# Two mixture-of-experts stages: the second layer's weights fetched per tile into a ring of four, in place of a table held whole in SBUF

## The edit

The tables `w2a` and `u2` are gone, and with them their fetches ahead of the stages (the counts that the engines wait for fall by 16). A ring `W2` of four buffers of 256 KB is added to both stages. SyncE fetches the expert's second-layer weights for every tile behind `W1`; into a buffer in use it waits for the result matmuls of the tile four earlier (`s_y`). The fetch counts on the same semaphore as the tile's other weights, and TensorE's wait ahead of a tile's first half asks for all of them. TensorE reads `W2` at fixed addresses, so it loads no expert numbers, and its wait for the biases and tables ahead of the stage is dropped.

```diff
--- before.py
+++ after.py
@@ -826,27 +826,25 @@
 
         ffn = ExitStack()
         sf = alloc(ffn)
-        w2a = sf("w2a", [P, E * F])
         b1a = sf("b1a", [P, E * FT])
         b2a = sf("b2a", [P, E * D])
 
         route(nc, top, chain, bank, a, X, C, V, wr0, br0, mv, st6, var, rstd, tmp, plan_i, expert_i, slots[0], s_fill, 16 * len(fills), keyvals,
-              [(w2a, "w2a"), (b2a, "b2a"), (b1a, "b1a")], s_ffn0)
+              [(b2a, "b2a"), (b1a, "b1a")], s_ffn0)
         expert_sems = ExpertSems(top, nc)
-        experts(nc, expert_sems, chain, bank, 0, X, C, (a["w1a"], w2a, b1a, b2a, None, None), expert_i, slots[0], byrow[0], s_ffn0, 48, None, s_out)
+        experts(nc, expert_sems, chain, bank, 0, X, C, (a["w1a"], a["w2a"], b1a, b2a, None, None), expert_i, slots[0], byrow[0], s_ffn0, 32, None, s_out)
         ffn.close()
         kvx.close()
 
 
         with ExitStack() as ctx1:
             s7 = alloc(ctx1)
-            u2 = s7("u2", [P, E * F])
             c1 = s7("c1", [P, E * FT])
             cg = s7("cg", [P, E * FT])
             c2 = s7("c2", [P, E * D])
             attention(nc, top, chain, bank, a, X, C, V, Kq, VW, wr1, norm, byrow[0], plan_i, cum, expert_i, start_i, slots[1],
-                      [(u2, "w2b"), (c2, "b2b"), (c1, "b1b"), (cg, "bgb")], s_ffn1)
-            experts(nc, expert_sems, chain, bank, 1, X, C, (a["w1b"], u2, c1, c2, a["wgb"], cg), expert_i, slots[1], byrow[1], s_ffn1, 64, out,
+                      [(c2, "b2b"), (c1, "b1b"), (cg, "bgb")], s_ffn1)
+            experts(nc, expert_sems, chain, bank, 1, X, C, (a["w1b"], a["w2b"], c1, c2, a["wgb"], cg), expert_i, slots[1], byrow[1], s_ffn1, 48, out,
                     s_out, start_i)
 
 
@@ -1052,6 +1050,7 @@
         xs = [sb(f"xs{i}", [P, ROW]) for i in range(XS_N)]
         xT = [sb(f"xT{i}", [P, P]) for i in range(2)]
         W1 = [sb(f"W1{i}", [P, F]) for i in range(W_N)]
+        W2 = [sb(f"W2{i}", [P, F]) for i in range(W_N)]
         WG = [sb(f"WG{i}", [P, F]) for i in range(W_N)] if gated else None
         hg = [sb(f"hg{i}", [P, F]) for i in range(2)] if gated else None
         hT = [sb(f"hT{i}", [P, F]) for i in range(2)]
@@ -1099,6 +1098,9 @@
                 if i >= W_N:
                     sp.wait_ge(s_hb, T0 + i - W_N + 1)
                 sp.dma_start(W1[i % W_N][:, :], w1[:, bass.ds(e(i) * F, F)]).then_inc(s_ew[i % W_N], 16)
+                if i >= W_N:
+                    sp.wait_ge(s_y, T0 + i - W_N + 1)
+                sp.dma_start(W2[i % W_N][:, :], w2[:, bass.ds(e(i) * F, F)]).then_inc(s_ew[i % W_N], 16)
 
             for k in range(4):
                 sp.wait_ge(s_sc[k], 16 * (rounds(4, k) + len(range(k, NT, 4))))
@@ -1136,10 +1138,10 @@
                     if i >= 2:
                         pe.wait_ge(s_ra, T0 + i - 1)
                     if gated:
-                        pe.wait_ge(s_ew[i % W_N], 16 * rounds(W_N, i % W_N) + 32 * (i // W_N + 1))
+                        pe.wait_ge(s_ew[i % W_N], 32 * rounds(W_N, i % W_N) + 48 * (i // W_N + 1))
                         hidden(i, WG, BA[i % 2], s_ha, 0, FT)
                     else:
-                        pe.wait_ge(s_ew[i % W_N], 16 * (i // W_N + 1))
+                        pe.wait_ge(s_ew[i % W_N], 32 * (i // W_N + 1))
                         hidden(i, W1, BA[i % 2], s_ha, 0, HALF)
 
             def second_half(i):
@@ -1157,12 +1159,10 @@
                 if i >= 2:
                     pe.wait_ge(s_yb, T0 + i - 1)
                 for t in range(FT):
-                    last = pe.matmul(BY[i % 2][:, 0:D], hT[i % 2][:, t * P:(t + 1) * P], w2[:, bass.ds(e(i) * F + t * D, D)],
+                    last = pe.matmul(BY[i % 2][:, 0:D], hT[i % 2][:, t * P:(t + 1) * P], W2[i % W_N][:, t * D:(t + 1) * D],
                                      start=(t == 0), stop=(t == FT - 1))
                 last.then_inc(s_y, 1)
 
-            e = picks(pe, expert_i, "expert", E - 1, 20, NT - 1)
-            pe.wait_ge(s_w, w_count)
             turn(0)
             first_half(0)
             turn(1)
```

## The program it belongs to

```python
def _L0_ffn_ref(x, Wr, br, W1, b1, W2, b2):          # E=8, H=128, DFF=512
    probs = softmax(xt @ Wr + br)
    gate = max(probs); idx = argmax(probs)
    h1 = maximum(einsum('th,ehf->etf', xt, W1) + b1[:, None, :], 0.0)
    ye = einsum('etf,efh->eth', h1, W2) + b2[:, None, :]
    y = einsum('te,eth->th', one_hot(idx, E), ye) * gate[:, None]

def _L1_ffn_ref(x, router_w, w1_w, w1_b, w2_w, w2_b, wg_w, wg_b):   # K=2
    token_probs, probs_idx = top_k(softmax(x @ router_w.T), K)
    for each expert:
        y = gelu(einsum('bsd,fd->bsf', x, wgw) + wgb)
        h = y * (einsum('bsd,fd->bsf', x, w1w) + w1b)
        out = einsum('bsf,df->bsd', h, w2w) + w2b
        acc = acc + out * g[..., None]
```

## Where the time went without the edit

| | |
|---|---|
| time, median of 3 runs | 752.32 us (751.63 to 754.21) |
| profiled execution | 750.84 us, span 749.0 us |
| PE / PEld busy | 639.1 us (85%) / 538.4 us (72%) |
| DVE / ACT / POOL busy | 433.1 / 326.2 / 190.0 us |
| HBM read / written | 43.75 / 19.89 MB |
| second layer's matmuls (L1160) | x312, 41.5 us, idle before them 1.5 us |
| fetch of `w2a` / `u2`, 2,048 KB each, median from issue to landing | 7.6 / 9.7 us |

### Profiler output for the unedited kernel

How to read it: one execution, slowest core, us unless ns; L and a number is a source line. 1 busy time by engine, 2 the same in 40 slices (tenths; PEclk the granted TensorE clock), 3 DMA queues, 4 the chain that set the end, 5 groups by cost and what they waited for, 6 DMA issues and landing times. The chain is left out here.

```text
span 749.0 us, 14994 instructions
## 1 busy us (share of the span) xinstructions
PE 639.1 (85%) x4452; PEld 538.4 (72%) x4452; DVE 433.1 (58%) x1553; ACT 326.2 (44%) x847; POOL 190.0 (25%) x259
## 2 busy tenths in 40 slices
PE   3948999998939938999999999999999319999990
PEld 2536999895529935777777777777777319999990
DVE  6588333256505645876767676767676614656563
ACT  1643345113623414565555555555555005444440
POOL 0065972110534630000202020202020222434341
PEclk9978999999969977999999999999999759999995
DMA  7089000944026634000000000000000038585835
GB/s 230 22 154 208 6 0 0 186 69 141 29 89 192 196 111 105 1 1 1 16 0 14 0 14 0 14 0 14 0 14 0 15 100 251 168 281 165 289 116 169
DMA packets 67298, 63.35 MB, mean 85 GB/s; under 512 B 18284, under 2 KB 49009, under 8 KB 66992
## 3 DMA queue, kind: packets, MB, share of 16 engines
q1 hardware_dynamic: 63728, 56.39, 28.9%
q0 software_dynamic: 3520, 6.35, 2.5%
HBM read 43.75 MB, written 19.89 MB: 85 GB/s over the span
## 5 line engine op out<-in xcount | busy, mean ns | idle before, releaser
L1452 PEld LDWEIGHTS bank<-wide,t_PT 128*128 128x128 f32 x1024 | 131.7, 192 | 55.0 <-issue 47.5
L1452 PE MATMUL bank<-wide,t_PT 128*128 128x128 f32 x1024 | 136.8, 277 | 3.5 <-DVE X L1683 2.9
L1414 PE MATMUL bank<-wide,t_xq 128*128 128x512 f32 x260 | 135.1, 602 | 0.8 <-POOL t_xq L1379 0.8
L1525 ACT ACTIVATE t_PT<-bank 128x512 f32<-128x512 f32 x128 | 76.4, 597 | 126.8 <-PE bank L1467 126.8
L1544 DVE TENSOR_REDUCE t_nmx<-bank 128x1 f32<-128x512 f32 x130 | 89.5, 689 | 55.9 <-PE bank L1414 51.0
L1499 ACT ACTIVATE t_Pr<-bank,t_nmx 128x512 f32<-128x512 f32 x129 | 88.0, 682 | 4.5 <-DVE t_nmx L1544 4.5
L1268 POOL DMA_INDIRECT byrow<-e_y,e_dst x62 | 60.5, 976 | 91.5 <-DVE e_y L1236 75.4
L1221 DVE SCALAR_TENSOR_TENSOR e_hT<-bank,c,e_hg 128x128 f32<-128x128 f32 x156 | 43.9, 344 | 61.7 <-ACT e_hg L1192 60.0
L1467 PE MATMUL bank<-C,t_Pr 128*128 128x128 f32 x512 | 77.4, 274 | 0.3 <-ACT t_Pr L1499 0.3
L1129 PE MATMUL bank<-e_xT,e_W 128*128 128x128 f32 x496 | 70.7, 282 | 1.2 <-DMA e_W<-in_w1a 1.2
L1391 POOL DMA_INDIRECT slots<-t_rows,plan_i x28 | 27.0, 964 | 169.4 <-DVE plan_i L1671 163.0
(11 more groups left out here) (272 smaller groups left out, 988.2 us busy)
## 6 DMA issues: line engine op xcount, KB each, us to landing
slots<-fill SPq DMA_DIRECT2D x10, 1040.0 KB, 16.0
e_WG<-in_wgb SPq DMA_DIRECT2D x39, 256.0 KB, 3.2
e_W<-in_w1b SPq DMA_DIRECT2D x39, 256.0 KB, 4.0
e_W<-in_w1a SPq DMA_DIRECT2D x23, 256.0 KB, 3.4
e_xs<-slots SPq DMA_DIRECT2D x62, 65.0 KB, 3.0
w2a<-in_w2a SPq DMA_DIRECT2D x1, 2048.0 KB, 7.6
u<-in_w2b SPq DMA_DIRECT2D x1, 2048.0 KB, 9.7
e_back<-byrow SPq DMA_DIRECT2D x4, 512.0 KB, 6.6
```

Source lines behind the costliest of these rows:

```text
L1414: pe.matmul(BS[u % 4][:, :], xq[u // HEADS][:, :], Kq[:, hd, :], start=True, stop=True).then_inc(s_s, 1)
L1452: last = pe.matmul(BO[:, 0:D], PT[u % 2][:, t * P:(t + 1) * P], VW[:, u % HEADS, t, :], start=(t == 0), stop=(t == KT_N - 1))
L1525: act.activation(PT[u % 2][:, :], BT[u % 2][:, :], ACT.Copy).then_inc(s_pt, 1)
```

## Expected

The prediction took TensorE as the limit in both expert stages, busy 10.00 us in 10 us. Its terms, 4+4+5.6+2+1.4-0.5 = +16.5 us over the kernel before, gave 769 us, range 757 to 784.

## Measured

Slower: a run takes 2.8% more time than it did.

The changed kernel takes 774.29 us (median of 4 runs, 769.24 to 776.57) against 751.98 us for the kernel before on the same chips (749.89 to 754.21): ratio 1.0283, 95% interval 1.025 to 1.0316, or 22.3 us more. The profiled execution took 769.24 us with a span of 767.3 us; it is the shortest of its runs, and it is 18.4 us above the profiled execution of the kernel before.

What follows compares the result with a forecast made beforehand.

Steps and rivals of the forecast that it cites:

- Two tile periods of lead and a loop of 2.2 us a tile in the first stage: First stage: W2 fetches of 4.5 to 5 us against 3.9 us of lead make 2.2 us a tile, +4 us.
- One stop of the first stage, 2 us: First stage: a SyncE table load stops its queue, and with one tile period less lead costs +2 us once.
- Full DMA engines cost 4 us in the second stage's steady running: Second stage: added fetches make DMA engines just full, stretching the 5.7 us of lead that otherwise suffice; estimated +4 us.
- The stops of SyncE's table loads in the second stage cost one tile period more, 2.8 us, at each of two tiles: Second stage, tiles 13 and 26: queue stops, nearly hidden by the old lead, cost +2.8 us each, 5.6 us in sum.
- Each start waits for one more fetch, 0.7 us: Start of both expert stages: one more fetch to wait for, +0.7 us, twice, 1.4 us in the sum.
- Gain of 0.5 us from the dropped table fetches and TensorE's own table loads: Ahead of the stages, off the path: removed fetches and table loads were given a gain of 0.5 us.
- The other side, idle DMA share and a lead of two tiles hide it all, 752 us: Both stages: added fetches, landing and stops stay hidden, only removals count, 752 us; chances given: same 0.06, faster 0.04.

## Looking back

### Why the prediction held, and where its terms were off

The forecast was 769 us (757 to 784), slower with a chance of 0.90. The change took the kernel from 752.0 to 774.3 us, 22.3 us slower, where the sum of terms gave 16.5. The direction and the range held; of the terms, some were right, one did not occur and one was missing.

**The main cause.** The second layer's weights, a table that needed no fetch inside the stages, became the last fetch of every tile on an in-order queue, with two tile periods of lead. In the second stage this lead is shorter than the queue's stops and the landing times behind them; in the first, as far as these runs show, the added bytes are the larger part. Both halves of the change were timed alone. With the waits kept and only a quarter of the bytes fetched the kernel took 762.2 us, 10 us over the kernel before; with the bytes fetched on top of the old tables and no wait of TensorE on them it took 764.8 us, 12 us over. With eight buffers, so that the fetch hardly waits for a result, and table loads in batches of 3, so that the queue stops shortly, all the bytes were still moved and the kernel took 755.6 us, 3.6 us over the kernel before. So 18.7 of the 22.3 us came back with the lead and the short stops. Short batches alone made the kernel before 2.9 us faster, which leaves, by subtraction, about 6.5 us for the bytes and about 16 us for fetches that come too late.

**Two tile periods of lead and a loop of 2.2 us a tile in the first stage: right in size, its mechanism not shown.** The forecast was that a fetch of 4.5 to 5 us would stretch a tile from 1.96 to 2.2 us. PE showed 123 records in 15 us, a mean of 2.20 us a tile. But the fetch landed in 4.0 us (median, to 5.8 us at most), and the forecast's own loop gives (4.0+3.9)/4 = 1.98 us for that; the tiles did not run evenly but at 1.9 to 2.9 us. With only the traffic added, where no such loop exists, a tile took 2.25 us too. So the match of 2.20 and 2.2 is in good part luck. The stage took 47.9 us before and 56.3 after, 53.5 with only the traffic added, 52.6 with only the waits and a quarter of the bytes, 54.2 with eight buffers, and 53.6 with eight buffers and short batches. The bytes thus account for most of its 8.4 us (5.6 us alone, 5.7 with the lead restored and the stops short). Since the waits with a quarter of the bytes cost 4.7 us as well, the two overlap, and how they do stays open.

**One stop of the first stage, 2 us: right where it stands.** Two tiles behind the stop waited 1.70 and 0.67 us, where the kernel before waited for no fetch behind its start. With batches of 3 the stage took 56.7 us all the same: without the stop its time was lost elsewhere.

**Full DMA engines cost 4 us in the second stage's steady running: wrong.** The share of the DMA engines was forecast as just full, and 4 us were set down for it. It was 0.95 over 25 us at 319 GB/s, and PE was busy for all 25.00 of them. The share was right; that it costs was not: this term did not occur. The Trainium skill, in "DMA: Bandwidth & Descriptors" under Specifications, gives about 358 GB/s as a core's limit to HBM. This trace is consistent with it over long stretches (324 GB/s over 20 us at a share of 0.97), while single stretches of 5 us, reads and writes together, showed up to 372 GB/s.

**The stops of SyncE's table loads in the second stage cost one tile period more, 2.8 us, at each of two tiles: right in the idle time, short in the whole.** The idle time before the tiles grew from 0.82 and 0.80 us to 3.61 and 3.59 us, 2.8 us each. What the sum left out is what an idle TensorE does to its clock: behind the first stop the granted clock was 0.50, that is 1.2 GHz, and eight records took 2.05 us in place of 1.06. Over the second stage PE was busy 116.4 us in place of 112.7 for the same 975 records, 3.7 us that no term held. The Trainium skill, "TensorE: Matmul & The Clock Gate", under What's actually happening, says that throttled is the default state and activity releases it; the trace agrees, with 0.50 after the idle time and 1.00 again within 10 us. With batches of 3 the clock over that stage stayed at 0.97, the long idle stretches were gone and the whole kernel gained 11.8 us, while the same edit gave the kernel before 2.9 us: about 9 us of the change's cost lie in those stops and what they do. The second stage's terms added up to 10.3 us and it lost 10.4, and that is luck: the 4 us for full engines did not occur, and the 3.7 us of slower clock had no term.

**Each start waits for one more fetch, 0.7 us: right in kind, a little low.** The first weights were waited for 2.14 us in place of 1.21 in the first stage and 3.13 in place of 2.04 in the second, 0.9 and 1.1 us more.

**Gain of 0.5 us from the dropped table fetches and TensorE's own table loads: not seen.** The two traces differ by 18.4 us, and the two stages by 8.4 and 10.4; outside of them the changed kernel was 0.4 us shorter, 0.2 us of it ahead of the first stage, which is within what the traces differ by there. These loads stood ahead of the first rows' landing, and PE's first record of each stage still waited for that. The profiled execution of the changed kernel was its shortest, so about 4 us of the median's difference of 22.3 us are in no trace here. Over the traces of this case the first stage began at 221 us in some and 3 to 4 us later in others, with and without the change; that may be what is missing, but no trace of the slower executions shows it.

**The other side, idle DMA share and a lead of two tiles hide it all, 752 us: fell.** It comes near for the second stage alone once lead and stops are cured: with eight buffers and short batches it took 117.2 us with all the added bytes, against 118.1 in the kernel before and 114.9 in the kernel before with short batches.

### What to carry to other kernels

A table held in SBUF is more than saved traffic: it takes a fetch, and a wait for a consumer far down the pipeline, out of an in-order queue. Before such a table is turned into a ring, count for each fetch the tile periods between the release of its buffer and its first use, and set against them the landing time under the new load plus the longest stop of the issuing engine (here 7.4 us for two loads of 13 registers). If that does not fit, deepen the ring and shorten the stops together: here the ring alone gave back 10 us, the short batches alone 12, and both 19 of 22.

### What the runs showed of the hardware

- SyncE stood for 3.3 to 3.5 us for each load of 13 registers from the table in SBUF, about 0.26 us a register, and no fetch went out meanwhile (issues at 654.67, 658.43 and 662.04). A load of 3 took 1.0 us. The Trainium skill, "DMA: Bandwidth & Descriptors" under Latency and other measured facts, gives some 600 ns as the least time of such a load; the batches here are well above it.
- DMA engines at a share of 0.95 and 319 GB/s did not slow TensorE as long as the fetches were early. The same added reading did cost 12 us in the whole kernel with the tables kept: at the stops, where the queue had to catch up, and in the first stage, where a tile takes 1.96 us and not 2.83.
- The idle stretches of TensorE at the first stop of the second stage were followed by half clock in four kernels, though not always at once. After 3.61 us, and after 2.66 us in the kernel with eight buffers, the next eight records took 2.05 and 2.04 us in place of 1.06. After 2.77 us (second layer's weights on their own semaphores) and 2.45 us (only the traffic added) the next eight took 1.13 and 1.38 us, and the group of eight behind them, after a further 0.98 and 0.24 us of waiting for rows, 1.89 and 1.92 us: the fall came later, but it came. After 0.82 us, in the kernel before, the group took 1.13 us and those behind it 1.06.
